# Head sums gathered to batch rows by small DMAs and divided once a tile

## The edit

The values get a seventeenth column of ones for each head, so that each head's sum of exponentials comes out of the product with the values; `accum_out` goes. `o_sum` has three slots, ordered by `j`. Four DMAs a batch carry the 32 rows of each `j` to the batch's rows of `o_raw`, and once a tile, after the key splits of step `b` = 0, VectorE takes one reciprocal and one product of 128 rows into `o_rows`. The value bias moves to the copy of the turned rows on ScalarE. The ring of x tiles shrinks from 12 slots to 8, and the biases `ff_b1` get a place of their own.

```diff
-X_SLOTS = 12
+X_SLOTS = 8
+VALUE_COLS = HEAD_DIM + 1
+SUM_SLOTS = 3
+GATHER_LEAD = BPT + 2
 
 
 def x_slot(t):
-    return t if t < X_SLOTS else t - X_SLOTS + OWN
+    return t if t < OWN else OWN + (t - OWN) % (X_SLOTS - OWN)
...
-        bv_rows, bo_rows = sb("xa_bv_rows", [P, DIM]), sb("xa_bo_rows", [P, DIM])
+        bv, bo_rows = sb("xa_bv", [P, CH]), sb("xa_bo_rows", [P, DIM])
...
-        v_last = sb("xa_v_last", [BATCH, DIM])
-        v_last_rows = sb("xa_v_last_rows", [P, BPT, DIM])
-        last_part = sb("xa_last_part", [P, 2, DIM])
-        o_sum = sb("xa_o_sum", [P, DIM])
+        v_last = sb("xa_v_last", [BATCH, HEADS, VALUE_COLS])
+        v_last_rows = sb("xa_v_last_rows", [P, BPT, HEADS, VALUE_COLS])
+        last_part = sb("xa_last_part", [P, 2, GROUPS, GROUP_HEADS, VALUE_COLS])
+
+        o_sum = sb("xa_o_sum", [P, SUM_SLOTS, GROUP_HEADS, GROUPS, VALUE_COLS])
+        o_raw = sb("xa_o_raw", [P, 2, GROUP_HEADS, GROUPS, VALUE_COLS])
+        inv_sum = sb("xa_inv_sum", [P, GROUP_HEADS, GROUPS])
...
-        v = sb("xa_v", [P, 2, CH, DIM])
+        v = sb("xa_v", [P, 2, CH, HEADS, VALUE_COLS])
...
-        prob_sum = sb("xa_prob_sum", [P, 2, GROUPS])
-        inv_sum = sb("xa_inv_sum", [P, 2, GROUPS])
...
-        heads_out = vbank[:, 0:DIM].rearrange("p (g c) -> p g c", g=GROUPS)
+        heads_out = vbank[:, 0:HEADS * VALUE_COLS].rearrange("p (g j d) -> p g j d", g=GROUPS, j=GROUP_HEADS)
...
+            def gather_heads(n):
+
+                t, b = n // BPT, n % BPT
+                if b == 0 and t >= 2:
+                    sp.wait_ge(o_divided, t - 1)
+                sp.wait_ge(o_summed, n + 1)
+                for j in range(GROUP_HEADS):
+                    sp.dma_start(o_raw[SEQ * b:SEQ * (b + 1), t % 2, j], o_sum[SEQ * j:SEQ * (j + 1), n % SUM_SLOTS, j]).then_inc(o_gathered[b], 16)
...
                 if n >= 2 * BPT:
                     load_row(n - BPT)
-            for n in range(BATCHES - BPT, BATCHES):
-                load_row(n)
+                gather_heads(n - GATHER_LEAD)
...
+            for n in range(BATCHES, BATCHES + GATHER_LEAD):
+                if n - BPT < BATCHES:
+                    load_row(n - BPT)
+                gather_heads(n - GATHER_LEAD)
...
+            for n in range(2):
+                ins = nc.gpsimd.memset(v[:, n], 1.0)
+            ins.then_inc(values_set, 1)
+            nc.gpsimd.memset(v_last[:, :, :], 1.0).then_inc(values_set, 1)
...
+            def copy_oT(t):
+
+                act.wait_ge(o_turned, t + 1)
+                if t == 0:
+                    act.wait_ge(late_loaded, 16 * 3)
+                for c in range(CH):
+                    ins = nc.scalar.activation(oT[:, c], tile_area[0][:, c], ACT.Identity, bias=bv[:, c:c + 1])
+                ins.then_inc(oT_copied, 1)
...
-                nc.scalar.activation(v[:, n % 2], vbank[:, :], ACT.Copy).then_inc(v_copied, 1)
+                if n == 0:
+                    act.wait_ge(values_set, 2)
+                nc.scalar.activation(v[:, n % 2, :, :, 0:HEAD_DIM], vbank[:, :].rearrange("p (c h d) -> p c h d", c=CH, h=HEADS), ACT.Copy).then_inc(v_copied, 1)
...
-                    nc.scalar.activation(probs[:, n % 2, gr], score[:, gr, 0:KEYS], ACT.Exp, bias=neg_max[:, gr:gr + 1],
-                                         accum_out=prob_sum[:, n % 2, gr:gr + 1]).then_inc(probs_ready, 1)
+                    nc.scalar.activation(probs[:, n % 2, gr], score[:, gr, 0:KEYS], ACT.Exp, bias=neg_max[:, gr:gr + 1]).then_inc(probs_ready, 1)
...
             def sum_heads(n):
                 dve.wait_ge(o_ready, n + 1)
                 dve.wait_ge(last_weighed, n + 1)
-                nc.vector.tensor_tensor(o_sum[:, :].rearrange("p (g c) -> p g c", g=GROUPS), heads_out,
-                                        last_part[:, n % 2].rearrange("p (g c) -> p g c", g=GROUPS), ALU.add).then_inc(o_summed, 1)
-
-            def divide(n):
-
-                t, b = n // BPT, n % BPT
-                dve.wait_ge(o_summed, n + 1)
-                dve.wait_ge(inv_ready, n + 1)
-                if b == 0 and t > 0:
+                if n >= SUM_SLOTS:
+                    dve.wait_ge(o_gathered[(n - SUM_SLOTS) % BPT], 16 * GROUP_HEADS * ((n - SUM_SLOTS) // BPT + 1))
+                nc.vector.tensor_tensor(o_sum[:, n % SUM_SLOTS].rearrange("p j g d -> p g j d"), heads_out, last_part[:, n % 2], ALU.add).then_inc(o_summed, 1)
+
+            def divide(t):
+                for b in range(BPT):
+                    dve.wait_ge(o_gathered[b], 16 * GROUP_HEADS * (t + 1))
+                if t > 0:
                     dve.wait_ge(o_turned, t)
-                for j in range(GROUP_HEADS):
-                    rows = slice(SEQ * j, SEQ * (j + 1))
-                    ins = nc.vector.tensor_tensor(
-                        o_rows[SEQ * b:SEQ * (b + 1), :].rearrange("q (g r) -> q g r", g=GROUPS)[:, :, HEAD_DIM * j:HEAD_DIM * (j + 1)],
-                        o_sum[rows, :].rearrange("q (g r) -> q g r", g=GROUPS)[:, :, HEAD_DIM * j:HEAD_DIM * (j + 1)],
-                        inv_sum[rows, n % 2].unsqueeze(2).to_broadcast([SEQ, GROUPS, HEAD_DIM]), ALU.mult)
-                ins.then_inc(o_copied, 1)
-
-            def add_bv(t):
-                if t == 0:
-                    dve.wait_ge(late_loaded, 48)
-                dve.wait_ge(o_copied, BPT * (t + 1))
-                nc.vector.tensor_tensor(o_rows[:, :], o_rows[:, :], bv_rows[:, :], ALU.add).then_inc(o_biased, 1)
+                nc.vector.reciprocal(inv_sum[:, :, :], o_raw[:, t % 2, :, :, HEAD_DIM]).then_inc(inv_ready, 1)
+                dve.wait_ge(inv_ready, t + 1)
+                nc.vector.tensor_tensor(o_rows[:, :].rearrange("p (g j d) -> p j g d", g=GROUPS, j=GROUP_HEADS), o_raw[:, t % 2, :, :, 0:HEAD_DIM],
+                                        inv_sum[:, :, :].unsqueeze(3).to_broadcast([P, GROUP_HEADS, GROUPS, HEAD_DIM]), ALU.mult).then_inc(o_divided, 1)
...
                     sum_heads(n - 1)
                 if norms_at(t, b, 2):
                     find_moments([t + EARLY], norm_kinds(t), stats_count(t))
-                if 0 < n <= BATCHES:
-                    divide(n - 1)
-                if real:
-                    dve.wait_ge(probs_ready, GROUPS * (n + 1))
-                    nc.vector.reciprocal(inv_sum[:, n % 2], prob_sum[:, n % 2]).then_inc(inv_ready, 1)
                 if norms_at(t, b, 2):
                     guess_rstd(1 + t, slice(t + EARLY, t + EARLY + 1), norm_kinds(t))
-                if b == 0 and is_tile(t - 1):
-                    add_bv(t - 1)
                 if n + 2 < BATCHES:
                     split_k(n + 2, 0)
                     split_k(n + 2, 1)
+                if b == 0 and is_tile(t - 1):
+                    divide(t - 1)
...
-                    cols = slice(64 * gr, 64 * gr + 64)
+                    heads = slice(GROUP_HEADS * gr, GROUP_HEADS * (gr + 1))
                     for kc in range(2):
-                        ins = nc.tensor.matmul(heads_out[:, gr], probsT[:, gr // 2, 2 * kc + gr % 2], v[:, n % 2, kc, cols], start=(kc == 0), stop=(kc == 1))
+                        ins = nc.tensor.matmul(heads_out[:, gr].rearrange("p j d -> p (j d)"), probsT[:, gr // 2, 2 * kc + gr % 2],
+                                               v[:, n % 2, kc, heads].rearrange("p h d -> p (h d)"), start=(kc == 0), stop=(kc == 1))
...
-                        turn(tile_area[0], o_rows, o_biased, t, o_turned)
+                        turn(tile_area[0], o_rows, o_divided, t, o_turned)
...
-        self.ff_b1_raw = self.x[0:64, at:at + FFN // DIM].rearrange("p a d -> p (a d)")
-        self.ff_b2_raw = self.x[0:64, at + FFN // DIM:at + FFN // DIM + OWN].rearrange("p a d -> p (a d)")
+        self.ff_b1_raw = sb("ff_b1_raw", [P, FFN])[0:64]
+        self.ff_b2_raw = self.x[0:64, OWN + 4:2 * OWN + 4].rearrange("p a d -> p (a d)")
```

More of the change, by code:

```diff
@@ L188, in cross_attention @@
         pT_copied = [sem(f"xa_pT_copied{c}") for c in range(2)]
-        last_weighed, o_summed, inv_ready, o_ready, o_copied, o_biased = (
-            sem("xa_" + n) for n in ("last_weighed", "o_summed", "inv_ready", "o_ready", "o_copied", "o_biased"))
+        last_weighed, o_summed, inv_ready, o_ready, o_divided, values_set = (
+            sem("xa_" + n) for n in ("last_weighed", "o_summed", "inv_ready", "o_ready", "o_divided", "values_set"))
+        o_gathered = [sem(f"xa_o_gathered{b}") for b in range(BPT)]
         o_turned, oT_copied, x_biased, out_ready, x_updated = (sem("xa_" + n) for n in ("o_turned", "oT_copied", "x_biased", "out_ready", "x_updated"))
@@ L260, in load_row @@
                     sp.wait_ge(last_weighed, n - BPT + 1)
-                sp.dma_start(v_last_rows[:, n % BPT], g.v_last_dram[n:n + 1, :].partition_broadcast(P)).then_inc(row_loaded[n % BPT], 16)
+                sp.dma_start(v_last_rows[:, n % BPT].rearrange("p h d -> p (h d)"), g.v_last_dram[n:n + 1, :].partition_broadcast(P)).then_inc(row_loaded[n % BPT], 16)
```

(33 more changed lines are left out.)

## The computation

```python
q = _proj_heads(query, Wq, bq) * (1.0 / math.sqrt(D))
k = _proj_heads(key, Wk, bk)
v = _proj_heads(value, Wv, bv)
scores = jnp.einsum('bhqd,bhkd->bhqk', q, k)
attn = jax.nn.softmax(scores, axis=-1)
out = jnp.einsum('bhqk,bhkd->bhqd', attn, v)
out = out.transpose(0, 2, 1, 3).reshape(query.shape[0], query.shape[1], C)
return out @ Wo.T + bo
```

## Baseline

| what | us |
|---|---|
| median of 3 runs (lowest, highest) | 845.28 (844.56, 846.43) |
| the profiled execution, its own time | 848.32 |
| its span, slowest core (all cores) | 846.3 (835.0 to 846.3) |
| PE / DVE / ACT / POOL busy in the span | 749.8 / 676.7 / 489.5 / 430.6 |
| L626, division by head, x256 | 115.3 |
| L870, products with the values, x1024 | 126.0 |
| POOL's spread queries that PE waited for (L851), 20 to 600 us | 15.3 |
| DVE's probsT that PE waited for (L870), 20 to 600 us | 13.1 |
| span from 300 to 400: PE / DVE / ACT / POOL busy | 94.88 / 88.62 / 71.28 / 57.13 |

### Its profile

How to read it: one execution, slowest core, us unless ns; L and a number is a source line. 1 busy time by engine, 2 the same in 40 slices (tenths; PEclk the granted TensorE clock), 3 DMA queues, 4 the chain that set the end, 5 groups by cost and what they waited for, 6 DMA issues and landing times. The chain is left out here.

```text
span 846.3 us, 15995 instructions; the slowest of 8 cores (835.0 to 846.3 us)
## 1 busy us (share of the span) xinstructions
PE 749.8 (89%) x5635; PEld 705.1 (83%) x5635; DVE 676.7 (80%) x1403; ACT 489.5 (58%) x1248; POOL 430.6 (51%) x585
## 2 busy tenths in 40 slices
PE   3889889898999999999999999898678989999886
PEld 2889889798998988988989889887567888988865
DVE  2787887879889898898898998976556999889853
ACT  3667576576776766767768667633132445637420
POOL 3683663736647557367476573524114537666330
PEclk9989999899999999999999999999797989989988
DMA  5342122223232221120421220000135315332000
GB/s 150 97 105 56 48 60 77 48 66 60 48 72 80 64 63 43 58 64 20 78 49 39 58 56 21 8 1 1 48 95 166 97 45 178 98 125 75 1 1 12
DMA packets 31657, 53.58 MB, mean 63 GB/s; under 512 B 5014, under 2 KB 17114, under 8 KB 31580
## 3 DMA queue, kind: packets, MB, share of 16 engines
q1 hardware_dynamic: 31580, 52.58, 23.5%
HBM read 52.24 MB, written 0.33 MB: 62 GB/s over the span
## 5 line engine op out<-in xcount | busy, mean ns | idle before, releaser
L870 PE MATMUL xa_vbank<-xa_v,xa_probsT 128*128 128x64 f32 x1024 | 126.0, 277 | 13.1 <-DVE xa_probsT L609 13.1
L870 PEld LDWEIGHTS xa_vbank<-xa_v,xa_probsT 128*128 128x128 f32 x1024 | 121.5, 195 | 19.2 <-issue 19.2
L599 DVE SCALAR_TENSOR_TENSOR xa_kT<-xa_kbank,xa_bk,xa_kT 64x258 fp32r<-64x258 f32 x256 | 124.4, 486 | 9.2 <-ACT xa_kT L454 3.4
L465 ACT ACTIVATE xa_probs<-xa_score,xa_neg_max 128x257 f32<-128x257 f32 x256 | 118.3, 483 | 20.7 <-DVE xa_neg_max L605 20.7
L332 POOL TENSOR_TENSOR xa_ctx_lo<-xa_ctx_ring,xa_ctx_hi 128x516 fp32r<-128x516 f32 x64 | 82.7, 1293 | 89.8 <-ACT xa_ctx_hi L438 89.8
L626 DVE TENSOR_TENSOR xa_o_rows<-xa_o_sum,xa_inv_sum 32x64 f32<-32x64 f32 x256 | 115.3, 450 | 4.7
L454 ACT ACTIVATE xa_kT<-xa_kbank,xa_bk 128x516 fp32r<-128x516 f32 x128 | 88.4, 692 | 41.4 <-PE xa_kbank L825 39.6
L355 POOL TENSOR_TENSOR xa_last_part<-xa_v_last_rows,xa_probs 128x256 f32<-128x256 f32 x64 | 39.9, 624 | 96.1 <-issue 84.4
L825 PE MATMUL xa_kbank<-xa_ctx_hi,xa_wk_hi 128*128 128x258 f32 x256 | 82.0, 320 | 6.3 <-DVE xa_kT L599 3.2
L851 PE MATMUL xa_score<-xa_kT,xa_q_heads_twice 128*128 128x258 f32 x256 | 71.8, 310 | 15.3 <-POOL xa_q_heads_lo L345 15.3
L605 DVE TENSOR_REDUCE xa_neg_max<-xa_score 128x2 f32<-128x514 f32 x128 | 82.1, 682 | 2.0 <-PE xa_score L852 2.0
(11 more groups left out here) (307 smaller groups left out, 2119.5 us busy)
## 6 DMA issues: line engine op xcount, KB each, us to landing
xa_ctx_ring<-in_ctxT SPq DMA_DIRECT2D x64, 258.0 KB, 3.4
xa_v_last_rows<-v_last_dram SPq DMA_DIRECT2D x64, 128.0 KB, 4.1
mo_wv_raw<-in_mo_wv SPq DMA_DIRECT2D x16, 512.0 KB, 4.6
mo_wo_raw<-in_mo_wo SPq DMA_DIRECT2D x16, 512.0 KB, 4.6
mo_wqk_raw<-in_mo_wqk SPq DMA_DIRECT2D x4, 512.0 KB, 5.7
mo_wv_raw<-in_ff_w SPq DMA_DIRECT2D x4, 512.0 KB, 3.5
x<-in_x SPq DMA_DIRECT2D x14, 128.0 KB, 3.6
x<-in_x SPq DMA_DIRECT2D x1, 256.0 KB, 3.4
```

What stands on the lines that cost most here:

```text
L465: nc.scalar.activation(probs[:, n % 2, gr], score[:, gr, 0:KEYS], ACT.Exp, bias=neg_max[:, gr:gr + 1], accum_out=prob_sum[:, n % 2, gr:gr ...
L599: ins = nc.vector.scalar_tensor_tensor(kT[group_rows[1 - half], n % 2, c, half], kbank[c][rows, 0:KEY_COLS], bk[rows, c:c + 1], kT[rows, n ...
L870: ins = nc.tensor.matmul(heads_out[:, gr], probsT[:, gr // 2, 2 * kc + gr % 2], v[:, n % 2, kc, cols], start=(kc == 0), stop=(kc == 1))
```

## A guess before measuring

TensorE was taken to bound the kernel in cross attention, with VectorE's work costing time only where TensorE waits. From 845.3 us, 19 less for the divisions, 6 more for the first steps and 2 for the drain gave 834 us, range 824 to 847.

## On the chip

Change in run time: +1.0%.

The changed kernel takes 854.29 us (median of 4 runs, 851.94 to 855.55), the kernel before 844.99 us beside it: a ratio of 1.010, 95% interval 1.0082 to 1.0119. It is 9.3 us slower. Executions in which the cores of one die ran longer at a lower clock are left out of every ratio of this document: 4 of 13 of the kernel before beside the experiments, none of any other kernel.

The account below looks back on a forecast made before the run.

Parts of the forecast that it names:

- TensorE bounds the stage, and VectorE's work counts only where TensorE waits for it: Cross attention: TensorE busy 94.88 of 100 us, so the change can win at most 27 us over 16 tiles.
- Dividing by head holds up the last step of a tile; 1.1 to 1.3 us a tile come back: Last step of a tile: four divisions take 4.02 us; without them waits shrink, 18 to 20 us in all.
- 68 columns cost nothing against 64: TensorE's products with the values: 68 columns per product in place of 64 should cost nothing.
- The gather arrives about when it is needed; 0.4 us a tile: First step of a tile: small loads take 2.5 to 3.5 us with issues; VectorE copies probabilities late, 6 us charged.
- the forecast's 13 us: Two steps of each tile: 19 us won without the divisions, less 6 us charged in the first step.
- In the drain the gather costs 2 us: In the drain, where nothing hides the gather, it adds another 2 us.
- All 16 tiles alike: Cross attention: gains and charges per tile were taken as equal over 16 tiles, 19 us won and 6 us charged.
- a reciprocal and one product (0.2 + 0.45 us by similar rows): First step of a tile: both must fit, with four DMA issues and their landing, in 4.35 us before TensorE's turn.
- The way to a slower kernel that the prediction named, TensorE standing at each turn for 2 us: Gathers land 2 us later, 32 us of new waits: 858 us at worst, 850 half hidden; slower by over 0.2% 0.16.

## Looking back

### Why the prediction of 834 us was wrong

The prediction was 834 us (824 to 847) and faster with a chance of 0.75; measured were 854.29 us, slower. The main cause: the one product by which VectorE now divides a tile reads both its inputs from SBUF, as GpSimd's split of the context does, and in 59 of 80 steady tiles (tiles 5 to 14 on 8 cores) it becomes ready within 0.06 us of that split's start. In 37 of the 80 GpSimd's 1.27 us operation held it: 16 times it was ready on time and started 0.01 to 0.05 us behind the split, 21 times its gather had landed up to 1.0 us late as well. TensorE then stood for 1.23 us, and in 21 of the 37 its granted clock fell to half for a while. With one wait added, by which GpSimd starts that split only after the product, the kernel took 836.6 us in place of 854.3.

- **TensorE bounds the stage, and VectorE's work counts only where TensorE waits for it.** Right: with 106 us less work on VectorE, 6.6 us a tile, an undisturbed tile became 0.81 us shorter (33.75 to 32.94).
- **Dividing by head holds up the last step of a tile; 1.1 to 1.3 us a tile come back.** Right in place, a little small: that step went from 10.23 to 8.73 us, 1.5 us.
- **68 columns cost nothing against 64.** Right: sixteen products take 1.90 us in the steady stretch with either width.
- **The gather arrives about when it is needed; 0.4 us a tile.** The arrival was forecast a little early and the charge a little small: the last of the four gathers lands 3.6 us after the head sum (forecast: 2.5 to 3.5; up to 4.6 in 21 of 80 tiles), and the first step of a tile grew from 7.15 to 7.83 us, 0.68 us. By these two steps a tile wins 0.8 us, which over 16 tiles is the forecast's 13 us; that it comes out so well is luck, as both terms were too small (24 us for 19, 11 for 6) and the errors cancel.
- **In the drain the gather costs 2 us.** Too small at the place, about right at the end. From the last head sum to the last query logarithms the core took 28.4 us before and 33.4 us after (medians of the cores): the turn of the divided rows comes 5.1 us after the start of the last sum instead of 2.0, and a half-clock stretch follows. But from that sum to the end of the kernel the mean core took 272.8 us before and 274.5 after, and 276.1 with the wait on GpSimd, where the time at half clock in this part was as before (38 us). Why the later stages make up for some of it was not examined.
- **All 16 tiles alike.** Not so: the first 20 steps already held 28.2 us at half clock before. With GpSimd waiting they became 10.0 us shorter, the 44 steps behind them 4.4 us. That this kernel's 836.6 us comes near the forecast 834 is therefore in part luck.
- **The step that failed: "a reciprocal and one product (0.2 + 0.45 us by similar rows)".** The two did take 0.25 and 0.42 us where nothing interfered, but the product took up to 1.54 us where it met GpSimd, and the prediction had no term for that meeting. The rows to foresee it were in the trace of before (core 6, timeline):

```profile
304.70 1.26 DVE L626 TENSOR_TENSOR xa_o_rows<-xa_o_sum,xa_inv_sum 32x64 f32<-32x64 f32 x4
...
327.12 2.04 POOL L345 TENSOR_TENSOR xa_q_heads_lo<-xa_q_lo,xa_head_masks 128x512 fp32r<-128x512 f32 x2
327.77 0.41 DVE L614 TENSOR_TENSOR xa_o_sum<-xa_vbank,xa_last_part 128x256 f32<-128x256 f32 x1
328.22 4.02 DVE L626 TENSOR_TENSOR xa_o_rows<-xa_o_sum,xa_inv_sum 32x64 f32<-32x64 f32 x4
...
329.12 2.04 POOL L342 TENSOR_TENSOR xa_q_heads_twice<-xa_wk,xa_head_masks 128x512 fp32r<-128x512 f32 x2
```

The four divisions by head, which elsewhere take 0.9 to 1.3 us together, took 4.02 us under GpSimd's query spreading, each about as long as one of its operations (1.0 us), while the head sum, with one input from PSUM, took its usual 0.41 us under the same spreading. The prediction used that row as a cost to be removed and did not ask where the new product of two SBUF inputs would stand against GpSimd.

- **The way to a slower kernel that the prediction named, TensorE standing at each turn for 2 us.** The place was right, the mechanism and the size of the wait were not. A wait of 1.23 us in half of the tiles would have cost about 1.15 us each (34.09 less 32.94), some 9 us of the 13 won. What turned the sign was the clock: tiles with a half-clock stretch took 35.6 to 37.3 us. With every product made to wait for GpSimd's split the kernel took 888.2 us; with ten transposes of no use on TensorE to fill that same wait it took 849.6 us.
- **Slowest core.** The falls do not come on all cores alike. Before, the stretch from the 20th to the 64th head sum took 364.7 to 365.0 us on every core; after, 360.8 to 379.6. The mean of this stretch rose by 3.7 us, the slowest core by 14.6, and the slowest core is the kernel's time. The forecast had no term for a spread of the cores.

The Trainium skill, "SBUF — State Buffer", section "Who interferes with whom", says that a VectorE instruction with two SBUF inputs contends with a GpSimd instruction that reads SBUF, and that the one that issues second blocks until the other is through. The traces agree: the product took 0.42 us when it started first and 1.53 us when it started 0.03 us second, and GpSimd's split took 1.53 instead of 1.27 us in the first case. The page puts this down to a read interface of SBUF that the two engines share; no run here tested that by itself.

The Trainium skill, "TensorE: Matmul & The Clock Gate", section "A second HAM failure mode: psum-queue depth-cycling", tells of a kernel whose clock goes back and forth because TensorE idles briefly between its groups of matmuls. The traces here agree that short idle times can be enough, here with one such wait a tile: 21 of 37 waits of 1.23 us were followed by a half-clock stretch, and of 80 waits of 1.48 us 55 were; with ten transposes in that wait it was 2 of 80.

### What to carry to other kernels

When work is moved on VectorE, look at what GpSimd does at the new moment: here a product of two SBUF tensors that started just behind a GpSimd operation of 1.27 us took 1.53 us in place of 0.42, and a race decided by 0.03 us goes differently in each tile and on each core. If GpSimd has time to spare, one wait on its side settles the race (17.7 us here). On a TensorE that hardly ever stands, count a new wait of a microsecond not as a microsecond but with the clock that may fall after it; if it can't be removed, work that keeps TensorE from standing may be cheaper, and on 8 cores the unluckiest one is timed.

### What the runs showed of the hardware that was not expected

- A wait of 1.23 us in an otherwise dense stream could be enough for TensorE's granted clock to fall: a late tile took 34.09 us at full clock and up to 37.3 us with a half-clock stretch. The length of a wait does not decide it alone: the kernel before had a wait of 0.8 us for GpSimd's spread queries in every tile of the same stretch and not one fall, while with GpSimd held for the product falls also came behind waits of 0.53 and 0.63 us for the divided rows. What decides is left open.
- The falls come in runs of tiles, on some cores and not on others: with every product held, cores 0 and 6 had one in each of the ten counted tiles, core 7 had none in the first six and then one in each of the last four.
- Four issues of 32-row SBUF-to-SBUF DMAs kept the queue busy for 2.4 us in most tiles (0.6 us each), and for up to 3.4 us in some; each landed in 1.8 us (median).
